# Where VectorE waits for its own last sum, in a four-layer graph network on one core

## The edit

In both sums the wait for the last sum is no longer an instruction ahead of the address work. It is attached to the sum itself, so the address work stands ahead of it. The wait for TensorE's product stays where it was. Nothing else changes.

```diff
     def count_add(c, w):
         dve.wait_ge(*counted((c + 1) * PATHC.tiles))
+        to = counting.count[:, ds(w, 1), :].rearrange("p a n -> p (a n)")
+        ins = dve.tensor_tensor(to, to, bank[banks + c % COUNT_BANKS][:, 0:SIGNS], ALU.add)
         if c:
-            dve.wait_ge(*summed(c))
-        to = counting.count[:, ds(w, 1), :].rearrange("p a n -> p (a n)")
-        dve.tensor_tensor(to, to, bank[banks + c % COUNT_BANKS][:, 0:SIGNS], ALU.add).then_inc(*summed.inc())
+            ins._wait_ge(*summed(c))
+        ins.then_inc(*summed.inc())
...
             dve.wait_ge(*multiplied(s + 1))
+            g = G[:, ds(windows[s % BATCH], 1), :].rearrange("p w d -> p (w d)")
+            ins = dve.tensor_tensor(g, g, bank[s % banks][:], ALU.add)
             if s:
-                dve.wait_ge(*added(s))
-            g = G[:, ds(windows[s % BATCH], 1), :].rearrange("p w d -> p (w d)")
-            dve.tensor_tensor(g, g, bank[s % banks][:], ALU.add).then_inc(*added.inc())
+                ins._wait_ge(*added(s))
+            ins.then_inc(*added.inc())
```

## What the kernel has to compute

```python
# layer 0, twice: 8 relations, 4 bases
coef = comp[etypes]
m = sum(coef[:, b, None] * (h @ basis[b])[src] for b in range(4))
agg = segment_sum(m * norm[:, None], dst, num_segments=n)
out = agg + bias + h @ loop_w
# layer 1: 32 relations, 8 bases
weight = einsum('rb,bio->rio', w_comp, bases)
msg = einsum('ni,rio->rno', x, weight)[etype, src] * norm
out = segment_sum(msg, dst, num_segments=n) + h_bias
```

## The kernel as it stood

| what | before |
|---|---|
| median of 3 runs | 3163.71 us (3155.44 to 3164.91) |
| the profiled execution's own time | 3166.57 us |
| span in the profile | 3165.1 us |
| TensorE (PE) busy | 2981.6 us, 94% |
| VectorE (DVE) busy | 2091.6 us, 66% |
| GpSimd (POOL) busy | 1171.0 us, 37% |
| the 664 sums into G (L987) | 456.0 us busy, 687 ns each, 140.4 us idle just before them |

### One profiled run, no edit

The page is one execution under the profiler, slowest core; times in us unless marked ns, Lnnn a source line. Parts: engine busy times, 40 slices in busy tenths (PEclk is TensorE's granted clock), DMA queues, the critical chain, the costliest instruction groups (busy, mean ns, idle before and its releaser), DMA issues.

```text
span 3165.1 us, 44246 instructions
## 1 busy us (share of the span) xinstructions
PE 2981.6 (94%) x14658; PEld 2180.8 (69%) x14658; DVE 2091.6 (66%) x5076; ACT 1277.5 (40%) x2250; POOL 1171.0 (37%) x938
## 2 busy tenths in 40 slices
PE   5898998999979989999999999999999999999999
PEld 2333675444743357875458998789987999779987
DVE  7999323887358863345367678667776776767777
ACT  5666432002340033342154455345542555435554
POOL 4666236665456643442103022511135101431022
PEclk9999998999989999999999999999999999999999
DMA  3555523665236642324003001210014001130012
GB/s 86 159 164 160 172 80 121 173 171 151 80 120 176 174 122 94 98 89 139 7 34 103 15 31 50 92 46 13 31 50 129 14 8 64 43 103 15 8 64 79
DMA packets 129586, 279.39 MB, mean 88 GB/s; under 512 B 22726, under 2 KB 45574, under 8 KB 128338
## 3 DMA queue, kind: packets, MB, share of 16 engines
q0 software_dynamic: 40320, 132.15, 14.7%
q1 hardware_dynamic: 87602, 141.76, 14.2%
q10 hardware_dynamic: 1440, 2.62, 0.2%
HBM read 227.85 MB, written 27.48 MB: 81 GB/s over the span
## 4 chain that ended last, share of the span: by engine, by line
PE 75%; DVE 10%; another core or an unknown queue 6%; DMA 3%; ACT 3%; issue 3%; POOL 1%; SPq 1%; DVEq 0%; POOLq 0%; ACTq 0%
PE bank L155 15%; PE bank L157 15%; PE bank L156 15%; PE bank L885 11%; PE bank L2481 5%; PE bank L2145 3%; PE bank L1785 2%; PE bank L860 2%; DVE y_tile L2097 1%; DVE y_tile L2099 1%; DVE x_stats L2080 1%; DMA yT_lo<-yT_new_lo 1%; PE bank L896 1%; PE bank L1053 1%
## 5 line engine op out<-in xcount | busy, mean ns | idle before, releaser
L885 PE MATMUL bank<-gathered,selector 128*128 x1328 | 649.8, 614 | 62.4 <-SPq L848 30.3
L987 DVE TENSOR_TENSOR G<-G,bank 128x512 f32 x664 | 456.0, 687 | 140.4 <-PE bank L885 118.3
L885 PEld LDWEIGHTS bank<-gathered,selector 128*128 128x128 f32 x1328 | 230.3, 193 | 327.7 <-issue 319.4
L2569 ACT CAST probT<-bank 128x512 fp32r<-128x512 f32 (+2 forms) x480 | 212.2, 515 | 262.8 <-PE bank L2481 262.0
L1453 POOL TENSOR_TENSOR weight_parts<-weight_ring,weight_parts 128x512 fp32r<-128x512 f32 x130 | 187.4, 1442 | 305.4 <-ACT weight_parts L1386 305.3
L1412 DVE TENSOR_TENSOR lhs_parts<-G,lhs_parts 128x640 fp32r<-128x640 f32 x122 | 102.4, 840 | 298.9 <-ACT lhs_parts L1384 298.7
L2651 DVE CUSTOM_DVE_ANT_0 prob<-bank,count_by_src 128x512 f32<-128x512 f32 (+1 forms) x480 | 258.3, 588 | 58.6 <-PE bank L157 58.6
L2577 DVE TENSOR_TENSOR probT<-bank,probT 128x512 fp32r<-128x512 f32 (+2 forms) x480 | 254.2, 585 | 52.1 <-ACT probT L2569 51.3
L870 ACT COPY G<-bank 128x512 f32<-128x512 f32 x160 | 82.3, 653 | 494.4 <-issue 252.0
L155 PE MATMUL bank<-weight_parts,lhs_parts 128*128 128x512 f32 x680 | 268.7, 395 | 12.8 <-POOL weight_parts L1453 7.9
L157 PE MATMUL bank<-weight_parts,lhs_parts 128*128 128x512 f32 x680 | 267.1, 393 | 0.0
(11 more groups left out here) (294 smaller groups left out, 6819.0 us busy)
## 6 DMA issues: line engine op xcount, KB each, us to landing
weight_ring<-in_L_gnn_basis SPq DMA_DIRECT2D x64, 256.0 KB, 2.7
weight_ring<-in_L_gnn_bases SPq DMA_DIRECT2D x64, 256.0 KB, 2.7
x_L<-x_rows SPq DMA_DIRECT2D x50, 256.0 KB, 4.4
x_rows<-x_L SPq DMA_DIRECT2D x50, 256.0 KB, 5.3
yT_hi<-yT_new_hi SPq DMA_DIRECT2D x4, 2560.0 KB, 11.0
yT_lo<-yT_new_lo SPq DMA_DIRECT2D x4, 2560.0 KB
count_rows<-count SPq DMA_DIRECT2D x10, 642.0 KB, 8.6
count_by_dst<-count_rows SPq DMA_DIRECT2D x10, 642.0 KB, 4.2
```

Of the source, the lines that this page charges most:

```text
L885: pe.matmul(bank[s % banks][:], sel[:, s % SELECTORS, :], xs[:, ds(slot[s % BATCH], 1), :].rearrange("p t d -> p (t d)"), start=True, stop ...
L987: dve.tensor_tensor(g, g, bank[s % banks][:], ALU.add).then_inc(*added.inc())
L2569: ins = act.copy(hi, of)
```

## Measured

New time over old: 0.9981, so close to no change.

| | before | after |
|---|---|---|
| median of 20 runs each | 3162.35 us (3155.44 to 3167.53) | 3155.3 us (3150.28 to 3163.74) |
| ratio, with its 95% interval | | 0.9981 [0.9975, 0.9987] |
| the profiled execution's span | 3165.1 us | 3151.9 us |

The ratio is worth 6 us (4 to 8); the medians lie 7 us apart. The two profiled executions lie 13 us apart, which is more than the change gives: single executions of one kernel differ by as much. So the spans are not compared here, only stretches inside them.

A forecast was written before the change was run, and what follows sets the result against it. The prediction took VectorE to set the pace in layer 0's first half and in layer 1's trains, TensorE in layer 0's second half; 10 us gained less about 2 us taken back gave 3155.5 us, between 3147 and 3164.

The forecast's parts named there:

- the wait costs about 0.03 us a step: VectorE's gap before a sum into G: 0.30 us after the selector, against 0.27 us for a count's sum.
- no more could be had: Steps paced by VectorE: beyond about 0.03 us a step nothing is gained, since the selector itself then holds VectorE.
- address work that runs ahead of the wait: Gap between sums: letting the 57 ns of address work run ahead of the wait gives back about 0.03 us a step.
- The count's sums gain nothing: Count's sums: no gain, as their last sum is over two microseconds old and their wait long over.
- How many steps gain: Aggregations: layer 0's halves 125 steps (4 us) and 100 (3 us), layer 1 100 to 150 (3 to 4 us); 10 us.
- What is taken back: Aggregations: gathers, which come no faster, take back about 2 us of the 10 us.
- TensorE's own pace limits the gain: Layer 0's second half: TensorE is busy 99.16 of 100 us, so half the steps count, 100 or 3 us.
- what an aggregation gains stays to the end: After each aggregation: the gain stays, because the products that follow wait for the aggregation; no separate size given.
- The sum: Whole kernel: 10 us removed less about 2 us taken back, giving 3155.5 us.
- The other side: Sum and selector on VectorE: an attached wait holds up their overlap, 0.03 us on 350 steps, about 3174 us; slower 0.05.

## Looking back

### Why the prediction was nearly right in time, with one reason wrong and two terms mis-sized

**What shortens the step.** The main cause of the 6 us (ratio 0.9981 [0.9975, 0.9987]) is that a wait instruction of VectorE's own has gone from between the end of one sum and the start of the next. Before, 38 ns passed from the sum's end to the wait instruction, 68 more to the address work and 105 more to the next sum: the step took 0.900 us where VectorE needs 0.86 for sum and selector. The prediction said that the wait costs about 0.03 us a step and that no more could be had, as VectorE is then held by the selector. Both were borne out: selector to sum fell from 297 to about 266 ns, to the 263 ns (median) that a count's sum had already. In layer 1 a step became 0.039 us shorter (0.900 to 0.861), as the selector also starts 6 ns sooner after the sum.

**Why it does so.** This step of the prediction failed: it put the gain down to address work that runs ahead of the wait. The work does run ahead now (608 ns before its sum in the median, 104 before), but that was not needed. With the wait for the last sum back ahead of the address work and the wait for TensorE's product on the sum, the address work started 39 ns after the last sum's end (median; 38 to 39 for eight steps in ten), steps took 0.86 us as well, and the kernel took 3156.8 us, 0.9984 [0.9972, 0.9995] of the kernel before. With a wait instruction added ahead of the address work, for the sum before the last, which was over by then, steps stayed at 0.86 us too. So neither the order nor the number of instructions sets the step, only how much stands behind the last sum's end. The times of these kernels, from 0.9984 to 1.0004 of the kernel before at the same step of 0.86 us, can't tell this; the steps do.

**The count's sums gain nothing.** Right for their own spacing: 263 ns (median) behind the selector before and after. With the new order for them alone, the time was 0.23% over that of the whole change (3169.02 and 3161.21 us, both with one more register operation a step on TensorE and GpSimd), so the whole gain was gone, and steps in layer 1 took 0.90 us again.

**How many steps gain.** This term was too small. The prediction counted 125 steps in layer 0's first half, 100 in its second and 100 to 150 in layer 1, worth 10 us. The trace after the change has 106, 125 and 211 in trains, so layer 1 was the miss, and the trains' selector-to-sum time fell by 14 us, from 132 to 118.

**What is taken back.** This term was too small as well: about 2 us was forecast. In the two profiled executions VectorE's waits behind selectors rose by 10 us, from 115 to 125; if the trains gain 14 us as there, the ratio's 6 us leave 8 that were lost. The gathers of rows, with what they bring along, are the larger part of that: with all but the first eight tiles' gathers left out, the new order was worth 16 us (3114.52 to 3098.38), and layer 1's aggregation became 8.0 us shorter instead of 1.9. The forecast had the direction and named the gathers, but a fifth of the gain was set against them where more than half went. In layer 0's second half TensorE's own pace limits the gain, as forecast: 2.1 us for 125 steps, even without gathers, with TensorE busy over 99 of 100 us. That what an aggregation gains stays to the end fits these runs: without the gathers the three became 13 us shorter and the kernel 16.

**The sum.** That 3155.5 us was so near the measured 3155.3 is luck. Both errors have opposite signs: 10 less 2 gave 8 us, where 6 were measured (7 by the medians). And the 8 were taken from the first three runs' median of 3163.71 us, where that of all 20 is 3162.35.

**The other side.** A wait attached to a sum might have held up the overlap of sum and selector, for 3174 us. It didn't: the selector still starts 0.60 us after the sum, and the sum 0.26 us after the selector.

What stays open is which part of a gather sets the waits in layer 1: GpSimd's work on each, the landing, the ring's eight places, or TensorE's clock, which was granted at 0.98 there with the gathers and at 1.00 without. That wasn't tried.

### What to carry to other kernels

Where one engine's steps follow each other through their own semaphore, list what its queue has between the end of one and the start of the next, wait and register instructions included, and compare it with the work in between. Here 0.03 us on 444 steps was in it, and taking one instruction out of that stretch was enough. Then ask what feeds the steps. Here layer 1 had most of the shortened steps, 211, and its aggregation became no more than 2 us shorter, until the gathers that feed it were left out and it became 8 us shorter.

### What the runs showed of the hardware

- A wait instruction and the address work on VectorE's queue, 21 and 57 ns by their records, took 68 and 105 ns from their start to the next start where nothing hid them. Where the same wait instruction ran while the engine was still busy, steps were no longer than without it (0.86 us).
- One register operation a step ahead of the waits on TensorE and GpSimd, 664 and 480 in all, may cost the changed kernel some 0.15% (0.9996 [0.9986, 1.0005] against 0.9981 [0.9975, 0.9987], in two separate comparisons), about as much as the change to VectorE had given. It isn't settled: with the same operations and the two waits exchanged the kernel lay at 0.9984 [0.9972, 0.9995].
